# Two decoder layers on one core: the value projection and both probability-value products of a batch moved behind the transposes

## The chip, the cores and the metric

The kernel runs on one core of a Trainium2 chip. The metric is device time in microseconds (us) of one execution. The kernel before was timed three times; the median is 2017.94 us (2015.79 to 2018.27).

## The reference, cut to what matters

There are 128 batches of 128 rows with 256 features. Two layers follow each other, each with a cross attention of 16 heads of 16 features and a small feed-forward part; every part is added back to the rows after a gate. The part that the change touches is the attention of the second layer, in 32-bit floats throughout:

```python
def proj(x, W, b):
    return (x @ W.T + b).reshape(bs, -1, HEADS, D_K).transpose(0, 2, 1, 3)
qh, kh, vh = (proj(q, Wq, bq), proj(k, Wk, bk), proj(v, Wv, bv))
scores = jnp.einsum('bhqd,bhkd->bhqk', qh, kh) / jnp.sqrt(jnp.float32(D_K))
scores = jnp.where(mask[:, None] == 0, jnp.float32(-1000000000.0), scores)
attn = jax.nn.softmax(scores, axis=-1)
ctx = jnp.einsum('bhqk,bhkd->bhqd', attn, vh)
concat = ctx.transpose(0, 2, 1, 3).reshape(bs, -1, INPUT_DIM)
return concat @ Wo.T + bo
```

Here q is the normalized row block of the batch, and k and v are its context. The first layer's attention has no projections and no mask.

## The kernel before, in words

**Three passes.** All rows stay on the chip in `X`. The first pass (`step_a`) does layer 1 batch by batch, the second pass (`step_b`) the attention of layer 2 and the statistics of what follows, and a short third part (`step_c`) the last matmul, whose scale needs a maximum over everything. Every engine runs its own hand-written list of steps; semaphores alone tie them together. Ten steps at the seam hold a `step_a` and a `step_b` one after the other (`both_passes`).

**One step of the second pass** works on several batches at once: it takes the maxima of the scores of batch i, the exponentials of batch i-2, the weighing of the values of i-2, the output projection of i-3, the value projection of i+1 and the transposed input of i+4. `live(n)` says whether batch i+n exists. Eight heads are treated at a time, so every step has two halves, n = 0 and n = 1.

**TensorE in a step, in the order before:**

1. `fill_b(i, 0)`: score matmuls for the maxima (`max_mm`, L1013) and for the exponentials (`exp_mm`, L1017), 32 rows of the array each and four at a time, and then the matmul that subtracts the maximum (`add_shift`, L1008). I call this fill 0.
2. `attn_transposes`: four transposes (L1001) back to rows of what was weighed in the step before.
3. `project_pair`: eight matmuls (L1148) that project keys (odd steps) or queries (even steps) of two batches.
4. The value projection, four matmuls (L1161) into the first half of `bank_m`.
5. `fill_b(i, 1)`, the other half: fill 1.
6. The weighing of half n = 1: sixteen matmul records (L1022) of 17 columns in four column groups of the array, written into `bank_o`.
7. Two transposes of `attn` (L1177) and two of the normalized input `a_xn` (L1186).
8. The weighing of half n = 0 (L1022 again).
9. The output projection, four matmuls (L1205) into the second half of `bank_m`, called y below.

**The other engines in a step.** VectorE (DVE) adds y to `X` (L878), takes statistics (L882, L884), takes the maxima of half 0 (`max_of`, L809) and writes the mask of the next half into the same banks (`max_seed`, L868), then scales `attn` (L892, L804), prepares a mask (L897), adds the bias to the projected pair (L902), and takes the maxima of half 1 and writes their seed (L809, L868). `bank_max` is one pair of banks, so a fill can begin only after the seed behind the maxima of the fill before it: that is the wait for `b_max_seeded` at the head of `fill_b`. ScalarE (ACT) does the two exponentials (L559), the seeds of `bank_exp` (L617), the copies of `V` (L644), `cn_nT` (L652), `xn_T` (L661) and `attn_T` (L556), and normalizations. GpSimd (POOL) prepares masked keys and queries and the shift.

Of the kernel before, what the change touches and what calls it, by code (L numbers as in the profile page):

```python
# [38 lines left out]
def build(nc, x, ctx, mask, g_xattn, g_ffn, f8_kernel, in_scale, kernel_scale, f8_bias,  # L39
# [12 lines left out]
    with stack:  # L52
# [491 lines left out]
        def _(act):  # L544
# [76 lines left out]
            def step_b(i, k, live):  # L621
                odd = k % 2 == 1
                if live(5) and not live(4):
                    act.wait_ge(b_primed, 1)
                if live(-2):
                    act.wait_ge(b_scores, 2 * (i - 2) + 1)
                    exp_of(1).then_inc(b_probs_made, 1)
                if live(-2):
                    act.wait_ge(b_probs_made, 2 * (i - 2) + 1)
                    exp_seed(k % 2).then_inc(b_exp_seeded, 1)  # L630
                if not odd and live(4):
                    act.wait_ge(b_n1_made, (i + 4) // 2 + 1)
                    for n in range(2):
                        normed(a_xn[n], i + 4 + n, (k // 2 + 1) % 2, 2 + n).then_inc(b_xn_made, 1)
                if live(-7):
                    if odd:
                        act.wait_ge(b_n2_ready, (i - 7) // 2 + 1)
                    if live(-9):
                        act.wait_ge(b_n2_used, i - 8)
                    nc.scalar.activation(n2[k % 2], xs(i - 7), ACT.Identity, bias=col(shift4, i - 7),  # L640
                                         scale=col(rstd4, i - 7)).then_inc(b_n2_made, 1)
                if live(1):
                    act.wait_ge(b_v_proj, i + 2)
                    nc.scalar.activation(V[(k + 1) % RING][:, :, 0:DH],  # L644
                                         bank_m[:, 0:D].rearrange("p (h d) -> p h d", d=DH), ACT.Copy)\
                      .then_inc(b_v_out, 1)
                if live(-2):
                    act.wait_ge(b_scores, 2 * (i - 2) + 2)
                    exp_of(0).then_inc(b_probs_made, 1)
                if live(-3):  # L650
                    act.wait_ge(b_cn_Td, i - 2)
                    nc.scalar.activation(cn_nT.rearrange("p c t -> p (c t)"), bank_t[1][:, D:2 * D], ACT.Copy)\  # L652
                      .then_inc(b_cn_out, 1)
                if live(-1):
                    act.wait_ge(*mask_T_landed(i - 1))
                    if live(-2):
                        act.wait_ge(b_probs_made, 2 * (i - 2) + 2)
                    exp_seed((k + 1) % 2).then_inc(b_exp_seeded, 1)
                if live(4):
                    act.wait_ge(b_in_Td, i + 5)  # L660
                    nc.scalar.activation(xn_T[:, :, k % 2, :], bank_t[0][:, 0:D].rearrange("p (c t) -> p c t", c=DC),  # L661
                                         ACT.Copy).then_inc(b_in_out, 1)
                if live(-2):
                    act.wait_ge(b_attn_made, i - 1)
                    attn_copy().then_inc(b_attn_out, 1)
# [300 lines left out]
        def _(pe):  # L966
# [154 lines left out]
            def step_b(i, k, live):  # L1121
                odd = k % 2 == 1
                if live(5) and not live(4):
                    for b in bank_max + bank_exp:
                        last = mm(b, ident[:, :], ident[:, :].rearrange("p (o t) -> p o t", o=1)
                                  .broadcast_to([P, HG, P]), start=True, stop=True, skip_group_check=True)
                    last.then_inc(b_primed, 1)
                if live(0) and not live(-3):
                    pe.wait_ge(b_masked, i + 1)
                if live(-2) and not live(2):  # L1130
                    pe.wait_ge(b_shift_made, i - 1)
                fill_b(i, 0, k, live)
                if live(-3):
                    pe.wait_ge(b_attn_out, i - 2)
                    attn_transposes(i + 1 if odd and live(1) else None).then_inc(b_attn_back, 1)
                elif odd and live(1):
                    for b in range(1, 3):
                        pe.wait_ge(*ctx_landed(i + b, 1))
                if live(3):
                    pe.wait_ge(b_in_out, i + 4)  # L1140

                def project_pair(w, src):

                    for n in range(DC):
                        for c in range(DC):
                            if n == 1 and c == 0 and live(-1):
                                pe.wait_ge(b_shift_made, i)
                            last = mm(bank_t[0][:, n * D:(n + 1) * D].rearrange("p (b t) -> p b t", b=2),  # L1148
                                      w[:, c, n * P:(n + 1) * P], src(c), start=c == 0, stop=c == DC - 1)
                    last.then_inc(b_qk_proj, 1)  # L1150
                if odd and live(1):
                    project_pair(wkT, lambda c: ctx_pair[(k + 1) // 2 % 2][:, :, c, :])
                elif not odd and live(2):
                    project_pair(wqT, lambda c: xn_T[:, c, :, :])
                if live(-4):
                    pe.wait_ge(b_y_added, i - 3)
                if live(1) and not live(-2) and (k + AB) % 2 == 1:
                    pe.wait_ge(a_y_out, (i + AB - 9) // 2 + 1)
                if live(1):
                    for c in range(DC):  # L1160
                        last = mm(bank_m[:, 0:D], ctx_T[(k + 1) % RING][:, c, :], wvT[:, c, :],  # L1161
                                  start=c == 0, stop=c == DC - 1)
                    last.then_inc(b_v_proj, 1)
                fill_b(i, 1, k, live)
                if live(-2):
                    if live(-3):
                        pe.wait_ge(b_attn_normed, i - 2)
                    for c in range(DC):
                        for j in range(HG):
                            if live(4) and c == 0 and j == 2:  # L1170
                                pe.wait_ge(b_xn_made, i + 5)
                            weigh((k + 2) % RING, 1, c, j)
                if live(-3):
                    if not live(-2):
                        pe.wait_ge(b_attn_normed, i - 2)
                    for c in range(DC):
                        last = nc.tensor.transpose(bank_t[1][:, D + c * P:D + (c + 1) * P], attn[:, c * P:(c + 1) * P],  # L1177
                                                   identf[:, :])
                    last.then_inc(b_cn_Td, 1)
                if odd and live(1) or not odd and live(2):  # L1180
                    pe.wait_ge(b_qk_made, i + 3)
                if live(4):
                    if not live(-2):
                        pe.wait_ge(b_xn_made, i + 5)
                    for c in range(DC):
                        last = nc.tensor.transpose(bank_t[0][:, c * P:(c + 1) * P], a_xn[k % 2][:, c * P:(c + 1) * P],  # L1186
                                                   identf[:, :])
                    last.then_inc(b_in_Td, 1)
                if live(-2):
                    for c in range(DC):  # L1190
                        for j in range(HG):
                            if c == 0 and j == 0:
                                pe.wait_ge(b_probs_made, 2 * (i - 2) + 2)
                            if live(1) and c == 0 and j == 1:
                                pe.wait_ge(b_v_out, i + 2)
                            if live(1) and c == 0 and j == 2:
                                pe.wait_ge(b_masked, i + 2)
                            last = weigh((k + 2) % RING, 0, c, j)
                    last.then_inc(b_attn_made, 1)
                elif live(1):  # L1200
                    pe.wait_ge(b_v_out, i + 2)
                if live(-3):
                    pe.wait_ge(b_cn_out, i - 2)
                    for c in range(DC):
                        last = mm(bank_m[:, D:2 * D], cn_nT[:, c, :], woT[:, c, :], start=c == 0, stop=c == DC - 1)  # L1205
                    last.then_inc(b_y_made, 1)

            both_passes(step_a, step_b)
            pe.drain().then_inc(pass_end, 1)
# [46 lines left out]
```

## Time and profile before

| what | value |
|---|---|
| time, median of three | 2017.94 us |
| time of the profiled execution | 2023.01 us |
| its span, first to last instruction | 2021.2 us |
| TensorE (PE) busy | 1872.5 us, 93% of the span |
| VectorE (DVE) busy | 1764.1 us, 87% |
| ScalarE (ACT) busy | 1558.2 us, 77% |
| GpSimd (POOL) busy | 1338.1 us, 66% |
| mean granted clock of TensorE | 0.975 of full speed |

The second pass fills the span from about 780 to about 1905 us. Busy time is an average over stages; which engine sets the pace of a stage has to be read in the stage itself, from what each engine waits for. A matmul's recorded duration includes its way through the array, so the next one starts well before it ends; the distance from start to start is what a matmul costs.

### The profile page before, as it was taken

Reading aid. Unit: us, or ns where it says so; the run is one execution under the profiler, and the core shown is the slowest. Engines: PE = TensorE matmul, PEld = TensorE weight load, DVE = VectorE, ACT = ScalarE, POOL = GpSimd, SP = SyncE. Lnnn points to the kernel's source line nnn. Section 1 sums busy time; section 2 is a strip of 40 time slices with the busy share of each in tenths; the row PEclk is TensorE's granted clock in tenths of the full one; section 3 lists DMA queues with packets and bytes.
Section 4 is the critical chain, followed back from the end, with each engine's and each line's share of the span. In section 5 each row is a group of like instructions: output and inputs, shape, how many; then the busy total and the mean of one; then the engine's idle time right before and its main releaser. Section 6 shows DMA issues by size and latency. Waiting matters only on the chain.

```text
span 2021.2 us, 56091 instructions
## 1 busy us (share of the span) xinstructions
PE 1872.5 (93%) x22560; PEld 1302.0 (64%) x22560; DVE 1764.1 (87%) x3382; ACT 1558.2 (77%) x2439; POOL 1338.1 (66%) x2676
## 2 busy tenths in 40 slices
PE   3899999999999987999999999999999999999678
PEld 2566666666666655677777777767777777776354
DVE  5699999999999986899999999999999999998489
ACT  1799999999999983677777777777777777777489
POOL 2699999999999974466666666666666666665400
PEclk7999999999999997999999999999999999999789
DMA  2333333333333320112111122111121111111045
GB/s 75 92 96 98 96 101 98 96 97 97 103 96 96 96 74 19 39 44 45 44 45 44 44 44 45 44 42 42 44 44 44 43 44 42 44 43 38 10 143 191
DMA packets 273797, 135.61 MB, mean 67 GB/s; under 512 B 173184, under 2 KB 273536, under 8 KB 273536
## 3 DMA queue, kind: packets, MB, share of 16 engines
q1 hardware_dynamic: 273536, 132.03, 25.2%
q8 instruction: 176, 2.88, 0.6%
q14 instruction: 85, 0.70, 0.1%
HBM read 60.63 MB, written 33.55 MB: 47 GB/s over the span
## 4 chain that ended last, share of the span: by engine, by line
PE 55%; DVE 5%; ACT 1%; POOL 0%; POOLq 0%; issue 0%; DVEq 0%
PE bank_max L1013 13%; PE bank_t L1148 11%; PE bank_o L1022 7%; PE bank_m L1205 7%; PE bank_m L1161 5%; PE bank_o L1001 4%; PE bank_exp L1008 3%; PE bank_t L1177 2%; DVE X L956 2%; PE bank_t L1186 1%; DVE U L952 1%; DVE probs L959 1%; PE bank_exp L1017 1%; DVE bank_max L868 0%; ACT probs L559 0%; DVE a_nmax L809 0%
## 5 line engine op out<-in xcount | busy, mean ns | idle before, releaser
L559 ACT ACTIVATE probs<-bank_exp 128x1024 f32<-128x1024 f32 x512 | 524.7, 1025 | 299.3 <-PE bank_exp L1008 245.6
L809 DVE TENSOR_REDUCE a_nmax<-bank_max 128x8 f32<-128x1024 f32 x512 | 624.1, 1219 | 100.4 <-PE bank_max L1013 99.8
L1017 PE MATMUL bank_exp<-UM,U 32*128 32x256 f32 x4096 | 559.3, 391 | 3.4 <-ACT bank_exp L617 3.4
L1022 PE MATMUL bank_o<-probs,V 128*17 128x128 f32 x8192 | 325.3, 277 | 46.7 <-ACT probs L559 45.3
L1017 PEld LDWEIGHTS bank_exp<-UM,U 32*128 32x128 f32 x4096 | 360.1, 185 | 5.3 <-issue 4.8
L868 DVE CAST bank_max<-mask_b 128x1024 f32<-128x1024 bf16 x256 | 314.3, 1228 | 17.9 <-DVE a_nmax L809 0.5
L1022 PEld LDWEIGHTS bank_o<-probs,V 128*17 128x17 f32 x8192 | 180.4, 97 | 200.4 <-ACT probs L559 100.9
L1013 PE MATMUL bank_max<-UM,U 32*128 32x256 f32 x2048 | 295.1, 406 | 5.4 <-DVE a_nmax L809 3.2
L1013 PE MATMUL bank_max<-UM 32*128 32x256 f32 x2048 | 292.5, 403 | 7.8 <-DVE bank_max L868 7.8
L617 ACT ACTIVATE bank_exp<-sh_T 128x1024 f32<-128x1024 bf16 x256 | 262.4, 1025 | 4.3
L512 POOL TENSOR_SCALAR UM<-U,heads_eo 128x256 f32<-128x256 f32 x128 | 61.8, 483 | 271.4 <-DVE U L902 271.4
L1013 PEld LDWEIGHTS bank_max<-UM 32*128 32x128 f32 x2048 | 176.2, 185 | 98.4 <-issue 49.7
L1008 PE MATMUL bank_exp<-sh_T,ones_b 32*128 32x512 bf16 x1024 | 198.0, 382 | 7.9 <-ACT probs L559 0.7
L1013 PEld LDWEIGHTS bank_max<-UM,U 32*128 32x128 f32 x2048 | 177.8, 187 | 15.4 <-issue 3.8
L1001 PEld LDWEIGHTS bank_o<-identf,attn_T 128*128 128x128 f32 x1024 | 107.6, 140 | 96.4 <-issue 76.1
L556 ACT ACTIVATE attn_T<-bank_o 128x512 f32<-128x512 f32 x256 | 153.0, 598 | 19.4 <-PE bank_o L1022 19.4
L1001 PE MATMUL bank_o<-identf,attn_T 128*128 128x128 f32 x1024 | 167.9, 286 | 0.0
L523 POOL TENSOR_TENSOR ff_y<-ff_y,gamma_bc 128x256 f32<-128x256 f32 x128 | 93.2, 728 | 106.1 <-ACT ff_y L640 106.1
L563 ACT ACTIVATE xn<-X,a_shift,a_rstd 128x256 f32<-128x256 f32 x256 | 145.2, 591 | 5.2 <-POOL a_shift L462 5.2
L1205 PE MATMUL bank_m<-wT,ff_xy 128*128 128x256 f32 x512 | 147.0, 410 | 0.5 <-ACT ff_xy L652 0.5
L444 POOL CAST sh<-a_nmax 128x16 bf16<-128x16 f32 x256 | 105.7, 413 | 56.1 <-DVE a_nmax L809 56.1
L1161 PE MATMUL bank_m<-wT,ctx 128*128 128x256 f32 x512 | 132.7, 382 | 0.0
(165 smaller groups left out, 4078.7 us busy)
## 6 DMA issues: line engine op xcount, KB each, us to landing
X<-in_x SPq DMA_DIRECT2D x128, 128.0 KB, 2.3
ctx<-in_ctx SPq DMA_DIRECT2D x128, 128.0 KB, 2.3
out_y<-U SPq DMA_DIRECT2D x128, 128.0 KB, 2.1
ctx<-out_y SPq DMA_DIRECT2D x128, 128.0 KB, 2.2
out_y<-X SPq DMA_DIRECT2D x64, 256.0 KB, 2.1
mask_i<-in_mask_BxSxS_ik SPq DMA_DIRECT2D x128, 64.0 KB, 1.8
sh_T<-sh SPq DMA_TRANSPOSE x256, 2.4
sh_T<-mask_b SPq DMA_TRANSPOSE x128, 2.3
```

The lines of the kernel that those rows point to most:

```text
L559: return nc.scalar.activation(a_probs[n], exp_pair[:, :, :, :].rearrange("p i h t -> p (i h) t"), ACT.Exp, scale=SCALE)
L617: return nc.scalar.activation(exp_pair[:, :, :, :].rearrange("p i h t -> p (i h) t"), mask_T[ring].rearrange("p (o t) -> p o t", o=1).broa ...
L809: return v.tensor_reduce(a_nmax[:, k2, n * H // 2:(n + 1) * H // 2], max_pair[:, :, :, :].rearrange("p i h t -> p (i h) t"), axis=AX.X, op ...
L868: return v.tensor_copy(max_pair[:, :, :, :].rearrange("p i h t -> p (i h) t"), mask_b[ring].rearrange("p (o t) -> p o t", o=1).broadcast_t ...
L1001: last = nc.tensor.transpose(bank_o[:, g * P:(g + 1) * P], attn_T[:, g, :], identf[:, :])
L1008: last = mm(exp_pair[:, r % 2, :, :], ones_b[32 * r:32 * r + 32, :], sh_T[ring][32 * r:32 * r + 32, :], start=start, stop=False, skip_grou ...
L1013: return mm(max_pair[:, r % 2, 2 * c:2 * c + 2, :], now[0][32 * r:32 * r + 32, c, :], now[1][32 * r:32 * r + 32, c, :, :], start=start, st ...
L1017: return mm(exp_pair[:, r % 2, 2 * c:2 * c + 2, :], before[0][32 * r:32 * r + 32, c, :], before[1][32 * r:32 * r + 32, c, :, :], start=Fal ...
L1022: return mm(bank_o[32 * j:32 * j + VW, (2 * c + n) * P:(2 * c + n + 1) * P], V[k4][:, 8 * c + 2 * r + e, :], a_probs[n][:, r % 2 * HG + 2 ...
L1148: last = mm(bank_t[0][:, n * D:(n + 1) * D].rearrange("p (b t) -> p b t", b=2), w[:, c, n * P:(n + 1) * P], src(c), start=c == 0, stop=c = ...
L1161: last = mm(bank_m[:, 0:D], ctx_T[(k + 1) % RING][:, c, :], wvT[:, c, :], start=c == 0, stop=c == DC - 1)
L1205: last = mm(bank_m[:, D:2 * D], cn_nT[:, c, :], woT[:, c, :], start=c == 0, stop=c == DC - 1)
```

## The change

In the second pass TensorE's order becomes: fill 0, the four transposes of `attn_T`, the pair projection, fill 1, the transposes of `attn` and of `a_xn`, the value projection, the weighing of half 1, the weighing of half 0, y. Fill 1 comes four matmuls earlier, and the two weighings, which had the transposes between them, stand side by side. The wait for ScalarE's copy of `V` moves from the second weighing to y. On ScalarE the copy of `V` moves from ahead of the exponential of half 0 to behind that exponential and the copy of `cn_nT`. No instruction is added or removed, and VectorE, GpSimd and the DMA queue keep their order.

```diff
@@ -639,11 +639,6 @@
                         act.wait_ge(b_n2_used, i - 8)
                     nc.scalar.activation(n2[k % 2], xs(i - 7), ACT.Identity, bias=col(shift4, i - 7),
                                          scale=col(rstd4, i - 7)).then_inc(b_n2_made, 1)
-                if live(1):
-                    act.wait_ge(b_v_proj, i + 2)
-                    nc.scalar.activation(V[(k + 1) % RING][:, :, 0:DH],
-                                         bank_m[:, 0:D].rearrange("p (h d) -> p h d", d=DH), ACT.Copy)\
-                      .then_inc(b_v_out, 1)
                 if live(-2):
                     act.wait_ge(b_scores, 2 * (i - 2) + 2)
                     exp_of(0).then_inc(b_probs_made, 1)
@@ -651,6 +646,11 @@
                     act.wait_ge(b_cn_Td, i - 2)
                     nc.scalar.activation(cn_nT.rearrange("p c t -> p (c t)"), bank_t[1][:, D:2 * D], ACT.Copy)\
                       .then_inc(b_cn_out, 1)
+                if live(1):
+                    act.wait_ge(b_v_proj, i + 2)
+                    nc.scalar.activation(V[(k + 1) % RING][:, :, 0:DH],
+                                         bank_m[:, 0:D].rearrange("p (h d) -> p h d", d=DH), ACT.Copy)\
+                      .then_inc(b_v_out, 1)
                 if live(-1):
                     act.wait_ge(*mask_T_landed(i - 1))
                     if live(-2):
@@ -1152,6 +1152,24 @@
                     project_pair(wkT, lambda c: ctx_pair[(k + 1) // 2 % 2][:, :, c, :])
                 elif not odd and live(2):
                     project_pair(wqT, lambda c: xn_T[:, c, :, :])
+                fill_b(i, 1, k, live)
+                if live(-3):
+                    pe.wait_ge(b_attn_normed, i - 2)
+                    for c in range(DC):
+                        if c == 1 and live(4):
+                            pe.wait_ge(b_xn_made, i + 5)
+                        last = nc.tensor.transpose(bank_t[1][:, D + c * P:D + (c + 1) * P], attn[:, c * P:(c + 1) * P],
+                                                   identf[:, :])
+                    last.then_inc(b_cn_Td, 1)
+                if odd and live(1) or not odd and live(2):
+                    pe.wait_ge(b_qk_made, i + 3)
+                if live(4):
+                    if not live(-3):
+                        pe.wait_ge(b_xn_made, i + 5)
+                    for c in range(DC):
+                        last = nc.tensor.transpose(bank_t[0][:, c * P:(c + 1) * P], a_xn[k % 2][:, c * P:(c + 1) * P],
+                                                   identf[:, :])
+                    last.then_inc(b_in_Td, 1)
                 if live(-4):
                     pe.wait_ge(b_y_added, i - 3)
                 if live(1) and not live(-2) and (k + AB) % 2 == 1:
@@ -1161,49 +1179,27 @@
                         last = mm(bank_m[:, 0:D], ctx_T[(k + 1) % RING][:, c, :], wvT[:, c, :],
                                   start=c == 0, stop=c == DC - 1)
                     last.then_inc(b_v_proj, 1)
-                fill_b(i, 1, k, live)
                 if live(-2):
-                    if live(-3):
-                        pe.wait_ge(b_attn_normed, i - 2)
                     for c in range(DC):
                         for j in range(HG):
-                            if live(4) and c == 0 and j == 2:
-                                pe.wait_ge(b_xn_made, i + 5)
                             weigh((k + 2) % RING, 1, c, j)
-                if live(-3):
-                    if not live(-2):
-                        pe.wait_ge(b_attn_normed, i - 2)
-                    for c in range(DC):
-                        last = nc.tensor.transpose(bank_t[1][:, D + c * P:D + (c + 1) * P], attn[:, c * P:(c + 1) * P],
-                                                   identf[:, :])
-                    last.then_inc(b_cn_Td, 1)
-                if odd and live(1) or not odd and live(2):
-                    pe.wait_ge(b_qk_made, i + 3)
-                if live(4):
-                    if not live(-2):
-                        pe.wait_ge(b_xn_made, i + 5)
-                    for c in range(DC):
-                        last = nc.tensor.transpose(bank_t[0][:, c * P:(c + 1) * P], a_xn[k % 2][:, c * P:(c + 1) * P],
-                                                   identf[:, :])
-                    last.then_inc(b_in_Td, 1)
-                if live(-2):
                     for c in range(DC):
                         for j in range(HG):
                             if c == 0 and j == 0:
                                 pe.wait_ge(b_probs_made, 2 * (i - 2) + 2)
-                            if live(1) and c == 0 and j == 1:
-                                pe.wait_ge(b_v_out, i + 2)
                             if live(1) and c == 0 and j == 2:
                                 pe.wait_ge(b_masked, i + 2)
                             last = weigh((k + 2) % RING, 0, c, j)
                     last.then_inc(b_attn_made, 1)
-                elif live(1):
-                    pe.wait_ge(b_v_out, i + 2)
                 if live(-3):
                     pe.wait_ge(b_cn_out, i - 2)
+                    if live(1):
+                        pe.wait_ge(b_v_out, i + 2)
                     for c in range(DC):
                         last = mm(bank_m[:, D:2 * D], cn_nT[:, c, :], woT[:, c, :], start=c == 0, stop=c == DC - 1)
                     last.then_inc(b_y_made, 1)
+                elif live(1):
+                    pe.wait_ge(b_v_out, i + 2)
 
             both_passes(step_a, step_b)
             pe.drain().then_inc(pass_end, 1)
```

## Rows read from the trace of the kernel before

**Rows 1.** Busy time by stretch: window, length, each engine's busy time, PEclk, DMA.

```profile
787.00:799.00 12.00, 10.05 (x37) 6.89 (x37) 6.32 (x9) 1.46 (x3) 1.66 (x6) 0.64 0.15 34
1200.00:1400.00 200.00, 200.00 (x2145) 140.84 (x2144) 180.81 (x327) 149.58 (x234) 124.44 (x282) 1.00 0.20 44
```

**Rows 2.** Timeline of TensorE, one odd step: start, us, engine, line, tiles, [idle before].

```profile
1414.46 0.48 PE L1013 MATMUL bank_max<-UM 32*128 32x256 f32 x2
...
1415.76 0.66 PE L1001 MATMUL bank_o<-identf,attn_T 128*128 128x128 f32 x4
1416.25 1.89 PE L1148 MATMUL bank_t<-ctx,wT 128*128 128x256 f32 x8
1417.98 1.03 PE L1161 MATMUL bank_m<-wT,ctx 128*128 128x256 f32 x4
1418.93 0.48 PE L1013 MATMUL bank_max<-UM 32*128 32x256 f32 x2
...
1420.23 0.63 PE L1022 MATMUL bank_o<-probs,V 128*17 128x128 f32 x16
1420.79 0.44 PE L1177 MATMUL bank_t<-identf,attn 128*128 128x128 f32 x2
1421.06 0.38 PE L1186 MATMUL bank_t<-identf,xn 128*128 128x128 f32 x2
1421.41 0.63 PE L1022 MATMUL bank_o<-probs,V 128*17 128x128 f32 x16
1421.97 1.13 PE L1205 MATMUL bank_m<-wT,ff_xy 128*128 128x256 f32 x4
1423.03 0.48 PE L1013 MATMUL bank_max<-UM 32*128 32x256 f32 x2
```

**Rows 3.** Timeline of VectorE in the same step.

```profile
1415.64 1.23 DVE L809 TENSOR_REDUCE a_nmax<-bank_max 128x8 f32<-128x1024 f32 x1
1416.90 1.23 DVE L868 CAST bank_max<-mask_b 128x1024 f32<-128x1024 bf16 x1
...
1418.80 0.68 DVE L902 TENSOR_TENSOR U<-bank_t,bqk_T 128x512 f32<-128x512 f32 x1
```

**Rows 4.** Timeline of VectorE: the addition of y, first and last step of the regular stretch.

```profile
823.29 0.48 DVE L878 SCALAR_TENSOR_TENSOR X<-bank_m,gate,X 128x256 f32<-128x256 f32 x1 [0.57 <-PE bank_m L1205]
...
1851.74 0.48 DVE L878 SCALAR_TENSOR_TENSOR X<-bank_m,gate,X 128x256 f32<-128x256 f32 x1 [0.57 <-PE bank_m L1205]
```

**Rows 5.** Timeline of VectorE, the seeds ahead of fill 1 in two late steps.

```profile
1871.30 1.23 DVE L868 CAST bank_max<-mask_b 128x1024 f32<-128x1024 bf16 x1
...
1879.18 1.23 DVE L868 CAST bank_max<-mask_b 128x1024 f32<-128x1024 bf16 x1
```

**Rows 6.** Timeline of TensorE, fill 1 in the same two late steps.

```profile
1872.58 0.48 PE L1013 MATMUL bank_max<-UM 32*128 32x256 f32 x2 [0.91 <-DVE bank_max L868]
...
1880.55 0.48 PE L1013 MATMUL bank_max<-UM 32*128 32x256 f32 x2 [1.86 <-DVE bank_max L868]
```

**Rows 7.** Timeline of ScalarE in the odd step of rows 2.

```profile
1419.04 0.38 ACT L644 ACTIVATE V<-bank_m 128x256 f32<-128x256 f32 x1 [0.57 <-PE bank_m L1161]
1420.33 1.02 ACT L559 ACTIVATE probs<-bank_exp 128x1024 f32<-128x1024 f32 x1 [0.91 <-PE bank_exp L1008]
```

**Rows 8.** Chain that ended last, steps 0 to 2 at the seam: start, us, what.

```profile
787.42 1.71 PE bank_m L1161 x4
...
798.78 1.25 PE bank_m L1161 x4
...
809.93 0.86 PE bank_m L1161 x4
```

**Rows 9.** Timeline of TensorE at the seam, fill 0 of step 1.

```profile
792.99 2.08 PE L1013 MATMUL bank_max<-UM 32*128 32x256 f32 x8 [1.95 <-DVE bank_max L868]
```

**Rows 10.** Groups by line, 900 to 1900 us: count, busy us, mean ns, idle before.

```profile
L897 DVE TENSOR_SCALAR mask_b<-mask_i 128x128 bf16<-128x128 int32 x114 | 25.6, 225 | 0.0
```

**Rows 11.** Timeline of VectorE, mask preparation in one late step.

```profile
1855.73 0.69 DVE L897 TENSOR_SCALAR mask_b<-mask_i 128x128 bf16<-128x128 int32 x1
```

## The prediction

> **What bounds the kernel now.** I read the table of busy times first. TensorE leads with 93% of the span, but VectorE has 87%, and an average over three passes names no limit. So the next view was busy time by stretch. In the middle of the second pass TensorE is busy for 200.00 of 200.00 us at the full granted clock, VectorE for 180.81 of 200 [rows 1]. TensorE sets the pace there, and VectorE has a tenth of slack. The additions of y to `X` say how regular it is: from the first at 823.29 to the last at 1851.74 us lie 120 steps [rows 4], 8.570 us each. Whatever the change does to one step counts 120 times.
>
> The timeline of one step then shows where TensorE's time goes. Starts count, since records overlap. Fill 0 starts at 1414.46 and the next one at 1423.03: 8.57 us. Relative to its start the transposes begin at 1.30, the projection at 1.79, the value projection at 3.52, fill 1 at 4.47, the first weighing at 5.77, the four transposes at 6.33, the second weighing at 6.95 and y at 7.51 [rows 2]. Nothing there waits for long.
>
> The timeline of VectorE over the same step shows what comes next. After y it adds, takes statistics, takes the maxima at 1415.64 and writes the seed for fill 1 from 1416.90 for 1.23 us, so until 1418.13 [rows 3]. Fill 1 starts at 1418.93. The seed is ready 0.80 us early, and it is the value projection that covers it.
>
> **The change, part by part.**
>
> *Price of a change of array shape.* Eight projection matmuls take 1.73 us from start to start (1416.25 to 1417.98), 0.216 each. The four of the value projection take 0.95 until fill 1 starts, where 4 x 0.216 is 0.86 [rows 2]. So going over from the full array to groups of it costs 0.09. Four transposes go over to the projection, both on the full array, in 0.49 altogether.
>
> *TensorE's work after the change*, from the start of fill 1:
>
> - fill 1 until the next stage starts: 1420.23 - 1418.93 = 1.30;
> - four transposes going into a full-array stage: 0.49, as in fill 0's case (now 0.62 with the change of shape and a short wait behind them);
> - value projection going into a grouped stage: 0.95, as now;
> - first and second weighing in a row: one set into another shape is 0.56 (1420.23 to 1420.79). The trace has no second set behind a first. Four column groups run side by side, so a set is four rounds of 128 columns. Transposes move 128 columns too: the first two behind a change of shape take 0.27 (1420.79 to 1421.06), four take 0.49, so each further round costs 0.11, and the second set 0.44. Together 1.00;
> - y until fill 0: 1423.03 - 1421.97 = 1.06.
>
> That is 4.80. Ahead of fill 1 lie 3.52 up to the end of the projection plus 0.09 for the change of shape: 3.61. TensorE's own work falls from 8.57 to 8.41, by 0.16.
>
> Bounds for the second set: 0.44 if nothing happens between the sets, 0.56 if it pays like a set of its own. I take 0.44, since shape and bank stay the same.
>
> *What fill 1 waits for now.* It could start 3.61 after fill 0, at 1418.07, but the seed ends at 1418.13. How fast TensorE picks the seed up is shown by two late steps in which fill 1 already waits for it: seed ends 1872.53, matmul 1872.58, 0.05 later; seed ends 1880.41, matmul 1880.55, 0.14 later [rows 5, 6]. In the second step there is no value projection to take the wait for `b_y_added`, so two waits stand in front of fill 1; after the change one does, as in the first. I take 0.05; 0.14 is the bound. Fill 1 then starts at 1418.18, 3.72 after fill 0. A stall of 0.11 takes the place of 0.11 of the 0.16 gained. Period 3.72 + 4.80 = 8.52, against 8.57: 0.05 less, times 120 is **-6.0 us**.
>
> This loop closes: y done, VectorE's addition, maxima, seed, fill 1, and everything that now stands behind fill 1 up to y. VectorE's maxima of half 0 cannot come earlier, as they follow the addition and fill 0 itself.
>
> *Costed at nothing, and by what cover.* The transposes of `a_xn` wait for the biased pair, ready at 1418.80 + 0.68 = 1419.48, 5.02 after fill 0 [rows 3]; they come at 3.72 + 1.30 + 0.27 = 5.29, their weight load some 0.1 before: 0.1 to 0.2 of cover, the thinnest here. The second weighing waits for the exponential, which starts 1.40 after fill 1 and takes 1.02 [rows 2, 7]: done at 6.14, needed at 6.9. Behind it ScalarE copies `cn_nT` and then `V`, the latter 0.38 [rows 7] and the former of the same size; the value projection's last matmul starts near 6.2, so the copy of `V` is done near 7.0, and y needs it at 3.72 + 3.74 = 7.46. The seed of `bank_exp`, a tile of the exponential's size, ends near 8.0, needed at 8.52; two more copies end near 9, needed 1.3 and 1.8 after that fill 0, at 9.8 and 10.3. ScalarE loses slack and no time. The context load on SP waits for the value projection of the step before and is wanted two steps later; later by 2 us, it stays covered. GpSimd's masked keys follow the biased pair, which keeps its place.
>
> *The seam.* In steps 0 to 2 of the second pass the value projection stands on the chain itself, with 1.71, 1.25 and 0.86 us [rows 8]. Behind it the chain runs through fill 1, maxima and seed to fill 0, for which TensorE then waits 1.95 us in step 1 [rows 9] and again in steps 2 and 3. Moved behind fill 1, the projection falls into these waits. From 787 to 799 us the mean granted clock is 0.64 [rows 1], so the projection runs partly at 1.2 GHz; fill 1, moved up, will do so too, and I take off 0.3 to 0.4 twice: 1.4 + 0.9 + 0.8 = **-3.1 us**. Bounds: nothing, if the copy of `V` at the end of the step holds TensorE as long; 3.8, the whole sum; and some 4 us more if TensorE, idle for less, gets its full clock back earlier.
>
> *The end.* Two steps without new inputs gain some 0.3 each, and the step with the 0.91 wait [rows 6] loses about as much, as the value projection leaves that wait. Nothing.
>
> Sum: -6.0 - 3.1 = -9.1 us. The profiled execution took 2023.01 us with a span of 2021.2, so it would take 2013.9; it is 5.1 above the median of the runs. The same difference from the median gives 2017.9 - 9.1 = **2008.8 us**, -0.45%.
>
> **Rivals.**
>
> *TensorE keeps its whole gain.* If the seed came in time, the step would be 8.41: -0.16 x 120 = -19, with the seam 1996. For it: TensorE is the busy engine and loses one change of shape of seven. Against it: the seed's end, 1418.13, is after 1418.07. The Trainium skill says as much in TensorEngine Tiling (Array Packing), section Tiling Modes: switching the tiling mode drains the array. The trace agrees, at 0.09 a switch; by that rule alone this case would be the likely one. Chance 0.05.
>
> *The gain is eaten.* The pick-up costs 0.14 where I take 0.05: -6.0 + 10.8 - 3.1 = +1.7; or the second set costs 0.50, half way to its bound: -6.0 + 7.2 - 3.1 = -1.9. Both within 4 us, 2014 to 2020. For it: the margin of 0.05 a step is of the size of the readings. Against it: one wait, as in the first late step. Chance 0.15.
>
> *Slower: the biased pair comes late.* The transposes of `a_xn` hold up all that is behind them. The preparation of the mask (L897), ahead of the bias on VectorE, takes 0.22 us in the mean, but 0.69 in a late step [rows 10, 11]; with that, 0.47 more less 0.1 to 0.2 of cover is 0.3 a step. If every second step had it, 60 x 0.3 = +18, less 9: 2027. It decides from some 45 such steps on. Against it: with a mean of 0.225, the long one is rare. Chance 0.04.
>
> *Slower: the second weighing costs a whole set, 0.56.* 120 x 0.12 = +14.4 - 9.1 = +5.3: 2023; it decides from 0.55 on. For it: every set in the trace costs that. Against it: each of these stands behind a stage of another shape. Chance 0.04.
>
> **How the numbers follow.** The forecast, with the seam between 0 and 8 us, has the remaining 0.72: 2004 to 2012. About 0.2%, or 4 us, is what can be told from no change. Faster by more than that: 0.72 + 0.05, and a little of the eaten case, 0.79. Within: 0.13. Slower: 0.08. The range leaves out the whole gain below and the slow cases above, and holds most of the eaten one: 2001 to 2016.
>
> On the clock at the seam: the Trainium skill, TensorE: Matmul & The Clock Gate, Part 1, says that the throttled clock is the default and activity releases it. The 0.64 beside waits of 2 us agrees.
>
> **What would show it.** Right: a step of about 8.52 us; fill 1 of nearly every step with a wait of some 0.1 us on the seed (L868), TensorE no longer at 200 of 200; the two weighings within 1.00 us; the first addition of y about 3 us earlier. Wrong: a wait of L1186 for L902, of y for the copy of `V`, a step of 8.41 with no wait, or one above 8.57.

## The result and the profile after

The changed kernel takes 2006.76 us in the median of six runs (2006.0 to 2011.66); the kernel before, timed again beside it, 2017.24. The ratio is 0.9952, with a 95% interval of 0.9943 to 0.9962. It is faster, by 9.7 us going by the ratio and 10.5 going by the two medians, where 9.1 were forecast. The profiled execution took 2006.0 us, its span is 2004.2 us.

Busy time by stretch, the same two stretches as in [rows 1]; the granted clock is the third figure from the end:

```profile
787.00:799.00 12.00, 9.32 (x60) 6.35 (x60) 10.38 (x14) 4.44 (x7) 7.45 (x17) 1.00 0.26 44
1200.00:1400.00 200.00, 198.96 (x2177) 140.99 (x2170) 179.75 (x330) 151.58 (x236) 126.24 (x285) 1.00 0.18 44
```

TensorE is no longer busy for 200 of 200 us in the regular steps; a microsecond of waiting has come in. And at the seam the granted clock is 1.00 (2.4 GHz throughout) where it was 0.64 (partly 1.2 GHz).

Timeline of TensorE over one odd step (answers to [rows 2]):

```profile
1400.51 0.48 PE L1013 MATMUL bank_max<-UM 32*128 32x256 f32 x2
...
1401.80 0.66 PE L1001 MATMUL bank_o<-identf,attn_T 128*128 128x128 f32 x4
1402.30 1.89 PE L1148 MATMUL bank_t<-ctx,wT 128*128 128x256 f32 x8
1404.23 0.48 PE L1013 MATMUL bank_max<-UM 32*128 32x256 f32 x2
...
1405.53 0.44 PE L1161 MATMUL bank_t<-identf,attn 128*128 128x128 f32 x2
1405.80 0.38 PE L1170 MATMUL bank_t<-identf,xn 128*128 128x128 f32 x2
1406.02 1.03 PE L1179 MATMUL bank_m<-wT,ctx 128*128 128x256 f32 x4
1406.98 1.07 PE L1022 MATMUL bank_o<-probs,V 128*17 128x128 f32 x32
1407.98 1.13 PE L1199 MATMUL bank_m<-wT,ff_xy 128*128 128x256 f32 x4
1409.04 0.48 PE L1013 MATMUL bank_max<-UM 32*128 32x256 f32 x2
```

From fill 0 to fill 0 it is 8.53 us. Fill 1 starts 3.72 after fill 0, as forecast; its stage takes 1.30, the four transposes 0.49, the value projection 0.96, the two weighings together 1.00 (one row of 32 matmuls now), y 1.06.

Timeline of VectorE in the same step (answers to [rows 3]), and the additions of y at both ends of the regular stretch (answers to [rows 4]):

```profile
1401.69 1.23 DVE L809 TENSOR_REDUCE a_nmax<-bank_max 128x8 f32<-128x1024 f32 x1
1402.95 1.23 DVE L868 CAST bank_max<-mask_b 128x1024 f32<-128x1024 bf16 x1
...
1404.84 0.68 DVE L902 TENSOR_TENSOR U<-bank_t,bqk_T 128x512 f32<-128x512 f32 x1
```

```profile
812.14 0.48 DVE L878 SCALAR_TENSOR_TENSOR X<-bank_m,gate,X 128x256 f32<-128x256 f32 x1 [1.19 <-PE bank_m L1199]
...
1835.49 0.48 DVE L878 SCALAR_TENSOR_TENSOR X<-bank_m,gate,X 128x256 f32<-128x256 f32 x1 [0.87 <-PE bank_m L1199]
```

The seed ends at 1402.95 + 1.23 = 1404.18 and fill 1 starts at 1404.23: it waits for it, 0.05 behind. Before, the seed was 0.80 early. The last matmul of the projection makes room for fill 1 at 1402.30 + 1.73 + 0.09 = 1404.12, so 0.11 us of every step is spent on that wait. The busy times show only some 0.04 of it as idle, since the projection's recorded duration runs until 1402.30 + 1.89 = 1404.19. The 120 steps take 1023.35 us, 8.528 each, against 1028.45: 5.1 us less. The first addition of y comes 11.15 us earlier; 9.67 of that lies behind the pair projection of step -1, which starts at 775.31 instead of 776.79.

The chain that ended last (start, us, what) shows the loop that closed:

```profile
1400.62 0.48 DVE X L878
...
1401.76 1.16 DVE a_nmax L809
...
1402.95 1.24 DVE bank_max L868
1404.19 0.04 issue
1404.23 0.48 PE bank_max L1013 x2
```

Before, from 1400 to 1450 us, it ran through TensorE alone, from the value projection straight into fill 1:

```profile
1409.57 0.86 PE bank_m L1161 x4
1410.43 0.41 PE bank_max L1013 x2
```

### The profile page after: what moved, and what is told of

It reads as the page before. It is cut to its first block, busy times and chain, and to the rows that moved or that the text cites. A ratio compares the mean times of both kernels' runs of the same rounds, so it can differ in the third digit from the quotient of the medians.

```text
span 2004.2 us, 56214 instructions
## 1 busy us (share of the span) xinstructions
PE 1850.7 (92%) x22560; PEld 1291.6 (64%) x22560; DVE 1754.3 (88%) x3382; ACT 1561.8 (78%) x2439; POOL 1334.6 (67%) x2676
## 4 chain that ended last, share of the span: by engine, by line
PE 36%; DVE 23%; issue 1%; ACT 0%; POOL 0%; POOLq 0%; DVEq 0%
PE bank_max L1013 9%; PE bank_m L1199 7%; DVE bank_max L868 7%; PE bank_o L1022 6%; DVE a_nmax L809 6%; PE bank_m L1179 5%; PE bank_t L1161 2%; DVE X L878 2%; DVE X L956 2%; PE bank_t L1148 2%; PE bank_exp L1008 2%; DVE st_b L882 2%; DVE st_b L884 2%; PE bank_t L1170 1%; DVE U L952 1%; DVE probs L959 1%
## 5 line engine op out<-in xcount | busy, mean ns | idle before, releaser
L1022 PE MATMUL bank_o<-probs,V 128*17 128x128 f32 x8192 | 300.7, 276 | 44.3 <-ACT probs L559 42.6
L1022 PEld LDWEIGHTS bank_o<-probs,V 128*17 128x17 f32 x8192 | 191.5, 97 | 159.4 <-ACT probs L559 74.0
L878 DVE SCALAR_TENSOR_TENSOR X<-bank_m,gate,X 128x256 f32<-128x256 f32 x128 | 61.9, 484 | 108.0 <-PE bank_m L1199 108.0
```

The source lines that it names most:

```text
L1022: return mm(bank_o[32 * j:32 * j + VW, (2 * c + n) * P:(2 * c + n + 1) * P], V[k4][:, 8 * c + 2 * r + e, :], a_probs[n][:, r % 2 * HG + 2 ...
```

## The experiments

Two things were in question. First, what sets the regular step now. My theory: the loop through VectorE's seed, which eats 0.11 of the 0.16 us that TensorE saves. The rival: TensorE's own work in the new order. Second, where the early part of the gain comes from: the value projection leaving the chain, or the clock.

**Each part of the pass alone.** Two kernels have both orders and choose by step, on TensorE and on ScalarE alike. `steady_only` takes the new order where i >= 3, `seam_only` where i < 3:

```diff
+                if i >= 3:
+                    fill_b(i, 1, k, live)
...
+                else:
...
+                    fill_b(i, 1, k, live)
```

> New order from step 3 of the second pass on; steps up to 2 (the seam) keep the old order. If the gain in the regular steps is the 0.045 us a step of the traces, 120 steps give -5.4 us and the first addition of y stays at about 823 us: some 2011.5 us, ratio 0.997. If the rest of the gain is also made in regular steps (the two profiles differing at the seam only by chance of the clock), it is the full -10 us: 2007, ratio 0.995.

Measured: 2013.57 us, ratio 0.9975 (0.9963 to 0.9987), about -5 us.

> New order in steps up to 2 of the second pass alone, old order from step 3 on. If the seam gains only because the value projection leaves the chain: -3 us, ratio 0.9985. If filling TensorE's waits there also keeps its clock up: -5 to -10 us, ratio 0.995 to 0.9975, first addition of y at 813 to 818 us, granted clock near 1.00 from 787 to 799 us. Regular steps 8.57 us either way.

Measured: 2012.23 us, ratio 0.9965 (0.9953 to 0.9978), about -7 us. The two add up to the whole change within their intervals. Their traces keep the parts apart: the 120 regular steps take 1023.36 us in `steady_only`, as in the changed kernel, and 1028.44 in `seam_only`, as before; the first addition of y comes at 823.90 and at 814.20. Busy time by stretch, 787 to 799 us, of `steady_only` and then of `seam_only`:

```profile
787.00:799.00 12.00, 10.05 (x37) 6.91 (x36) 6.20 (x9) 1.46 (x3) 1.65 (x6) 0.64 0.14 32
```

```profile
787.00:799.00 12.00, 8.93 (x63) 5.90 (x60) 10.03 (x14) 2.97 (x7) 6.11 (x16) 1.00 0.18 44
```

The old order at the seam has the lower clock in these traces, the new one the full clock. So the change has two gains in different places. The one at the seam is the larger in the traces and by the middle values; the intervals of the two totals, about 2.5 to 7.5 and 4.5 to 9.5 us, overlap.

**Clock or chain at the seam.** The kernel before keeps its order here, and TensorE is given something to do while it waits; these four products (eight matmuls in the timeline) are not used:

```diff
                     last.then_inc(b_in_Td, 1)
+                if -1 <= i <= 1:
+                    pe.wait_ge(a_attn_normed, NB)
+                    for c in range(2 * DC):
+                        mm(bank_o[:, 0:D], identf[:, :], wvT[:, c % DC, :], start=True, stop=True)
```

> The kernel before, with four more matmuls of 256 columns into the idle bank_o behind the transposes of steps -1, 0 and 1 of the second pass, where TensorE waits for the seed; their product is not used, and the order is that of before. If the clock at the seam is held up by filling these waits, the granted clock from 787 to 799 us goes from 0.64 to near 1.00 and the time falls by what the slow matmuls cost, some -4 us, though the value projection stays on the chain. If the clock is not what the seam lost, no change, or up to +2 us where the added matmuls outlast the waits.

Measured: 2012.2 us, ratio 0.9966 (0.9954 to 0.9979). More work makes the kernel 7 us faster, where some 4 were expected. Busy time from 787 to 799 us, now at the full clock:

```profile
787.00:799.00 12.00, 11.13 (x74) 8.13 (x70) 9.89 (x13) 2.76 (x5) 6.11 (x15) 1.00 0.19 44
```

Timeline of TensorE of this kernel at the seam:

```profile
777.07 1.97 PE L1148 MATMUL bank_t<-ctx,wT 128*128 128x256 f32 x8
...
785.14 1.03 PE L1161 MATMUL bank_m<-wT,ctx 128*128 128x256 f32 x4
786.10 1.13 PE L1013 MATMUL bank_max<-UM 32*128 32x256 f32 x8
...
787.44 1.89 PE L1192 MATMUL bank_o<-wT,identf 128*128 128x256 f32 x8
```

And of `seam_only`, with the value projection behind fill 1 (its lines are five further down):

```profile
777.19 1.97 PE L1153 MATMUL bank_t<-ctx,wT 128*128 128x256 f32 x8
...
786.10 1.13 PE L1018 MATMUL bank_max<-UM 32*128 32x256 f32 x8 [0.66 <-DVE bank_max L873]
```

Fill 1 of step 0 starts 9.03 us after the projection of step -1 with the value projection ahead of it, and 8.91 with the projection moved. At the full clock the projection just fills the time until the seed is there (0.66 us of wait in its place), so taking it off the chain buys a tenth of a microsecond in this step.

The same over all three steps of the seam: from the pair projection of step -1 to the first addition of y it is 46.50 us in the kernel before (776.79 to 823.29, [rows 4]), 37.29 in `before_fill` and 37.01 in `seam_only`. The start in the kernel before, and the additions of y of the other two:

```profile
776.79 1.97 PE L1148 MATMUL bank_t<-ctx,wT 128*128 128x256 f32 x8
```

```profile
814.36 0.48 DVE L878 SCALAR_TENSOR_TENSOR X<-bank_m,gate,X 128x256 f32<-128x256 f32 x1 [0.57 <-PE bank_m L1209]
```

```profile
814.20 0.48 DVE L883 SCALAR_TENSOR_TENSOR X<-bank_m,gate,X 128x256 f32<-128x256 f32 x1 [0.57 <-PE bank_m L1260]
```

So 9.2 of these 9.5 us come with the clock, without any change of order, and 0.3 with the moved projection. The seam's gain is nearly all the clock's. What the lower clock made long on the chain of the kernel before was mostly the pair projection, 3.71, 3.71 and 3.58 us in steps 0 to 2 where it takes 1.73 in a regular step; step 0 on that chain:

```profile
783.71 3.71 PE bank_t L1148 x8
```

The totals show some 7 us and not 9.5, and the old order does not lose so much in every execution. `before_late_seed`, further down, keeps the old order at the seam; in its trace the clock there is 0.83, and the same way takes 43.08 us (775.43 to 818.51):

```profile
787.00:799.00 12.00, 7.68 (x39) 5.20 (x37) 8.61 (x11) 2.76 (x5) 5.57 (x16) 0.83 0.15 35
```

**Covering the seed.** The loop theory says that 0.43 us of matmuls ahead of fill 1 would give back all of the 0.11:

```diff
+                if live(-3):
+                    if live(-4):
+                        pe.wait_ge(b_y_added, i - 3)
...
+                    if live(1):
+                        mm(bank_m[:, 0:D], ctx_T[(k + 1) % RING][:, 0, :], wvT[:, 0, :], start=True, stop=False)
                 fill_b(i, 1, k, live)
...
+                elif live(1):
+                    mm(bank_m[:, 0:D], ctx_T[(k + 1) % RING][:, 1, :], wvT[:, 1, :],
+                       start=False, stop=True).then_inc(b_v_proj, 1)
```

> As changed, but from step 3 on the first half of the value projection's matmuls (c = 0) goes ahead of fill 1, the second half stays behind the transposes; all instructions and arithmetic the same. If the wait for the seed eats 0.11 us of each step, 0.43 us of matmuls cover it: steps of 8.41 us, 13 to 14 us below the changed kernel, about 1993 us, ratio to before 0.988, no wait of fill 1 on the seed. If TensorE's own work sets the step, 8.52 us as changed: 2007 us.

Measured: 1993.93 us, ratio 0.9872 (0.9858 to 0.9886), and on a second chip, with the expectation

> The kernel with half of the value projection ahead of fill 1 once more, on another chip: steps of 8.41 us, some 1993 us, ratio to before 0.987 to 0.989.

1990.54 us, ratio 0.9863 (0.9848 to 0.9879). This beats both kernels. Timeline of TensorE of the second of these runs: fill 1 of the step before, then fill 0, half the projection and fill 1 of the next:

```profile
1400.48 0.48 PE L1013 MATMUL bank_max<-UM 32*128 32x256 f32 x2
...
1404.85 0.48 PE L1013 MATMUL bank_max<-UM 32*128 32x256 f32 x2
...
1408.36 0.59 PE L1161 MATMUL bank_m<-wT,ctx 128*128 128x256 f32 x2
1408.89 0.48 PE L1013 MATMUL bank_max<-UM 32*128 32x256 f32 x2
```

Fill 1 now starts 4.04 after fill 0, TensorE is busy for 200.00 of 200 us again (1200 to 1400 us of the first run), and the step is 8.41 us, from fill 1 at 1400.48 to this one. In both runs the 120 regular steps take 1009.30 us, 14 less than in the changed kernel. The rival falls: TensorE's own work is 8.41, and the rest was the wait.

**The seed later.** One more statistics instruction on VectorE ahead of the seed of fill 1, in 100 steps, of both kernels:

```diff
                     settle(n_max)
+                    if 10 <= i < 110:
+                        mine(v.bn_stats(st6[:, :], gamma_bc[:, :]))
                     max_seed(k % RING).then_inc(b_max_seeded, 1)
```

> As changed, with one more statistics instruction over 256 columns of a constant on VectorE (0.33 to 0.42 us) ahead of the seed of fill 1 in 100 steps. If the loop through the seed sets the step, the whole of it appears: +33 to +42 us, 2040 to 2049 us. If TensorE's work sets it with the seed only just late, less than that: under +25 us.

> The kernel before with the same extra instruction in the same 100 steps. The seed is there 0.80 us early, so 0.33 to 0.42 later it is still covered: no change, 2017 us. If VectorE's share of the step is what limits, +10 us and more.

Measured: 2027.12 us for the changed kernel, ratio 1.005 (1.0035 to 1.0064), 20.4 us above the change without it; 2017.86 for the kernel before, ratio 1.0005 (0.9996 to 1.0015), no change. By the total alone the first lies in the range that I gave the rival, so the rows must decide. Timeline of VectorE of the changed kernel with the extra instruction:

```profile
1406.90 1.23 DVE L809 TENSOR_REDUCE a_nmax<-bank_max 128x8 f32<-128x1024 f32 x1
1408.05 0.42 DVE L889 BATCH_NORM_STATS2 st<-gamma_bc 128x6 f32<-128x256 f32 x1
1408.38 1.21 DVE L868 CAST bank_max<-mask_b 128x1024 f32<-128x1024 bf16 x1
```

From maxima to seed it is 1.48 instead of 1.26 us: the seed starts 0.22 later, not 0.33 to 0.42, since VectorE waited there for its own maxima anyway and the extra instruction began in that wait. The seed itself is 0.02 shorter. TensorE now stands idle for 0.24 us ahead of fill 1, for the seed (96 times from 900 to 1800 us), and seed and step come 0.20 later: the 120 regular steps take 1043.37 us, 20 more in the 100 that have the instruction. My size for the delay was off; that the whole of it appears is what the loop says. In the kernel before the 120 steps take 1028.59 us with it and 1028.45 without: it has room for it.

**What the neighbourhood of the weighings is worth.** The value projection between them:

```diff
                 if live(-2):
                     for c in range(DC):
                         for j in range(HG):
                             weigh((k + 2) % RING, 1, c, j)
+                if live(1):
+                    for c in range(DC):
+                        last = mm(bank_m[:, 0:D], ctx_T[(k + 1) % RING][:, c, :], wvT[:, c, :],
+                                  start=c == 0, stop=c == DC - 1)
+                    last.then_inc(b_v_proj, 1)
+                if live(-2):
                     for c in range(DC):
```

> As changed, but the value projection stands between the two weighings (transposes, weighing of half 1, value projection, weighing of half 0). Two more changes of array shape a step. By the rows of before (0.49 + 0.09, 0.56, 0.10 for the slow first matmul, 0.95, 0.56 against 0.49 + 0.95 + 1.00) TensorE's work behind fill 1 grows by 0.31 us, and as the loop through the seed passes through it, the step grows by all of it: 8.83 us, some 2043 us. If TensorE's idle 0.11 absorbed part: 8.72 us, 2030 us. If a change of shape costs nothing, 8.52 us and 2007 us.

Measured: 2055.89 us, ratio 1.0183 (1.0169 to 1.0196). Timeline of TensorE:

```profile
1401.39 0.44 PE L1161 MATMUL bank_t<-identf,attn 128*128 128x128 f32 x2
...
1401.97 0.63 PE L1022 MATMUL bank_o<-probs,V 128*17 128x128 f32 x16
1402.54 1.13 PE L1183 MATMUL bank_m<-wT,ctx 128*128 128x256 f32 x4
1403.60 0.63 PE L1022 MATMUL bank_o<-probs,V 128*17 128x128 f32 x16
1404.23 1.10 PE L1200 MATMUL bank_m<-wT,ff_xy 128*128 128x256 f32 x4
1405.26 0.48 PE L1013 MATMUL bank_max<-UM 32*128 32x256 f32 x2
```

From the transposes to fill 0 it is 3.87 us, against 3.51 as changed: 0.36 more, where 0.31 came out of the rows of before. Transposes to weighing 0.58, weighing to projection 0.57 and projection to weighing 1.06 are as worked out. The second weighing takes 0.63 up to y instead of 0.56; ahead of y stands the wait for ScalarE's copy of `V`, which starts at 1403.70 and ends at 1404.08, so I put the 0.07 down to that. All of it appears in the steps, as it lies in the loop: the 120 regular ones take 1067.15 us, 0.365 more each. The total is 13 us above the 2043 that were expected. The 0.05 a step make some 6 of these; the rest stays open.

**Why the projection has to move for that.** Whole projection ahead of fill 1 and ScalarE's copy of `V` ahead of the exponential, both from step 3 on, the weighings side by side all the same:

```diff
+                if live(-3):
+                    if live(-4):
+                        pe.wait_ge(b_y_added, i - 3)
...
+                    if live(1):
+                        for c in range(DC):
+                            last = mm(bank_m[:, 0:D], ctx_T[(k + 1) % RING][:, c, :], wvT[:, c, :],
+                                      start=c == 0, stop=c == DC - 1)
+                        last.then_inc(b_v_proj, 1)
                 fill_b(i, 1, k, live)
...
```

> From step 3 on the whole value projection ahead of fill 1 as in the kernel before, ScalarE's copy of V ahead of the exponential as before, but transposes next to fill 1 and the two weighings side by side behind them; seam as changed. The wait for the seed is then covered. If the exponential of half 0 comes due in its place (ready 2.47 us after fill 1 starts, second weighing reached at 2.32): steps of 8.56 us, about 2012 us. If nothing waits, 8.41 us and 1993 us.

Measured: 2011.36 us, ratio 0.9967 (0.9954 to 0.998), which is the seam's gain and no more. The pair of weighings takes 1.16 us from 1403.24 to y at 1404.40, 0.16 more than in the changed kernel, and fill 1 comes every 8.57 us (1401.37 to 1409.94):

```profile
1401.37 0.48 PE L1018 MATMUL bank_max<-UM 32*128 32x256 f32 x2
...
1403.24 1.23 PE L1027 MATMUL bank_o<-probs,V 128*17 128x128 f32 x32
1404.40 1.13 PE L1215 MATMUL bank_m<-wT,ff_xy 128*128 128x256 f32 x4
...
1409.94 0.48 PE L1018 MATMUL bank_max<-UM 32*128 32x256 f32 x2
```

The waits of this kernel from 900 to 1800 us have one that the changed kernel does not have, the weights of the second weighing waiting for the exponential (total us, times, longest):

```profile
PEld bank_o L1027 <- ACT probs L559: 26.1, 105, 0.2
```

So something must stand between fill 1 and the second weighing while ScalarE does its exponential. That is the role of the moved projection; half of it is enough.

**ScalarE's order.** The copy of `V` back ahead of the exponential, TensorE as changed:

```diff
+                if live(1):
+                    act.wait_ge(b_v_proj, i + 2)
...
                 if live(-2):
                     act.wait_ge(b_scores, 2 * (i - 2) + 2)
                     exp_of(0).then_inc(b_probs_made, 1)
```

> TensorE's order as changed, ScalarE's copy of V back ahead of the exponential of half 0. The copy then waits for the late value projection and the exponential behind it: second weighing some 1.1 us later, steps of 9.6 us, 2140 us. If ScalarE's order is indifferent, 2007 us.

Measured: 2133.86 us, ratio 1.0578 (1.0562 to 1.0594), near the 2140 that were expected. Timelines of ScalarE and of TensorE:

```profile
1405.43 0.39 ACT L644 ACTIVATE V<-bank_m 128x256 f32<-128x256 f32 x1 [2.57 <-PE bank_m L1179]
1405.71 1.02 ACT L559 ACTIVATE probs<-bank_exp 128x1024 f32<-128x1024 f32 x1
```

```profile
1406.78 0.63 PE L1022 MATMUL bank_o<-probs,V 128*17 128x128 f32 x16 [0.83 <-ACT probs L559]
```

ScalarE stands idle for 2.57 us for the late projection, the exponential behind it starts late, and the second weighing waits 0.83 beyond what the first leaves. Whoever moves a producer moves the place of its consumer too.

## Why the prediction was right, point by point

- **The price of a change of array shape, and the second set at 0.44.** Right. The pair of weighings takes 1.00 us, and `v_between` pays two more changes of shape at the prices read from before. The rival of a dear second set falls.
- **What fill 1 waits for.** Right, to the rounding: 3.72 us after fill 0, 0.05 behind the seed. TensorE's whole gain, the first rival, was there in TensorE's work but not in the time: `half_v` shows those 8.41 us once the seed is covered. The Trainium skill, TensorEngine Tiling (Array Packing), section Tiling Modes, states that a switch of mode drains the array. That rule names what is saved; the wait decides what of it is seen.
- **The regular steps.** -6.0 forecast, 5.1 in the traces, about 5 by `steady_only`. The difference is the rounding of 0.05 a step.
- **The covers.** They held. In the steps from 900 to 1800 us no wait of the transposes for the biased pair (the rival of the late pair) and none of y for the copy of `V` shows among TensorE's waits.
- **The seam.** The sign was right, the size was not: the term "1.4 + 0.9 + 0.8 = -3.1" measured about -7 in `seam_only`, the first addition of y came 11.15 us earlier where about 3 were forecast, and the mechanism fell. I took the value projection's time on the chain as the price and the clock as something to subtract. `before_fill` shows it the other way round: the projection's time off the chain is worth 0.3 us in all at the full clock, as fill 1 then waits for VectorE's seeds, and the clock is worth nearly all, mostly in the pair projections, which the prediction did not price. The 4 us for the clock stood in the prediction as a bound only.
- **The sum** came out at 9.7 where 9.1 were forecast. The regular steps gave a little less than their term and the seam more; `steady_only` and `seam_only` apart add up to 12, with intervals that reach down to the measured whole. That the sum came within a microsecond is in part luck, as the seam's term had the wrong cause and less than half the size. The profiled executions differ by 17.0 us in span, as the one of before lay 5.8 above its median; against the medians it must not be read.

## What to carry to other kernels

When a stage is moved away from in front of a wait, ask how early the thing waited for is: here 0.80 us of slack met 0.86 us of work, and the missing 0.06 with the 0.05 of picking up the seed ate two thirds of the 0.16 gained. Then look for the least piece that covers the wait, and leave only that there; moving half of the stage gave 13 to 16 us more than moving the whole. And an engine that looks busy enough can still lose its clock in a short stretch of waits: read the granted clock of that stretch before pricing its matmuls.

## What the runs showed of the hardware that was not expected

At the seam the kernel before has the granted clock at 0.64 while TensorE works in bursts with waits of about 2 us between them [rows 1, 9]. Eight more matmuls of 256 columns in each of three of these waits, 1.7 us of work each, bring it to 1.00 in `before_fill`, and the kernel gets 7 us faster for 5 us of useless work. The Trainium skill, TensorE: Matmul & The Clock Gate, Part 1, has the throttled clock as the default that activity releases; the trace agrees, 0.64 with the waits empty and 1.00 with them filled. How low the clock falls differs from one execution to the next: with the same waits empty it is 0.83 in `before_late_seed`.

Where two waits stand in front of one instruction, TensorE picked up what it had waited for more slowly: 0.05 us with one [rows 5, 6 and fill 1 of the changed kernel] and about 0.15 with two (the second late step of [rows 6], and y of `v_between`, 1404.08 to 1404.23). Fill 0 of step 3 shows it on one instruction: 0.05 in the kernel before (seed ends 814.46, fill 814.51), and 0.14 in `seam_only` (805.19, 805.33), where step 2 ends with the wait for the copy of `V` just ahead of it. No run was made to vary that alone.
